# Two pairs of PSUM banks in turn for the output projection of an attention and FFN layer

**Trace summary.** The page is one execution under the profiler, slowest core; times in us unless marked ns, Lnnn a source line. Parts: engine busy times, 40 slices in busy tenths (PEclk is TensorE's granted clock), DMA queues, the critical chain, the costliest instruction groups (busy, mean ns, idle before and its releaser), DMA issues.

```text
span 4313.2 us, 30432 instructions; the slowest of 8 cores (4301.5 to 4313.2 us)
## 1 busy us (share of the span) xinstructions
PE 1917.3 (44%) x6809; PEld 705.8 (16%) x6864; DVE 2631.2 (61%) x4870; ACT 1138.6 (26%) x1936; POOL 54.0 (1%) x104
## 2 busy tenths in 40 slices
PE   1544443445534454444455544444444444444444
PEld 0211111112111111111111231111111111111111
DVE  2275674674756736567373206777777777777776
ACT  4332331323313323233232342111111111111111
POOL 0000000000000000000000000000000000000000
PEclk9855556556565565655656756666666666666666
DMA  2001001010010001101003430000000000000000
GB/s 84 30 30 44 22 30 37 30 44 15 30 41 25 29 30 33 35 21 34 29 27 114 134 110 10 5 10 11 10 12 11 12 10 12 13 10 10 10 10 5
DMA packets 49103, 131.56 MB, mean 31 GB/s; under 512 B 8610, under 2 KB 16930, under 8 KB 48803
## 3 DMA queue, kind: packets, MB, share of 16 engines
q1 hardware_dynamic: 39012, 95.51, 7.5%
q0 software_dynamic: 9920, 34.09, 2.0%
HBM read 95.50 MB, written 34.08 MB: 30 GB/s over the span
## 4 chain that ended last, share of the span: by engine, by line
DVE 52%; PE 22%; issue 9%; ACT 9%; DMA 6%; DVEq 1%; ACTq 0%; SPq 0%; POOLq 0%
PE psO L625 3%; PE psA L486 2%; PE psB L486 2%; DVE qbmF L153 2%; DVE quF L177 2%; DVE qcAF L220 2%; DVE qcBF L195 2%; DVE qcBF L213 2%; DVE qcAF L204 2%; DVE quE L177 2%; DVE qcA L220 2%; PE psC L592 2%; DVE qcA L204 2%; DVE qcB L195 2%; DVE qcB L213 2%
## 5 line engine op out<-in xcount | busy, mean ns | idle before, releaser
L625 PE MATMUL psO<-PT,vaug 128*65 128x512 bf16 x576 | 360.1, 625 | 320.2 <-DVE PT L618 254.9
L1015 PE MATMUL psO<-wdqT,hqT_t 128*128 128x512 bf16 x688 | 299.1, 609 | 83.2 <-ACT hqT_t L1004 68.9
L609 ACT ACTIVATE PT<-psC,nb 128x512 bf16<-128x512 f32 x320 | 219.5, 686 | 377.5 <-PE psC L592 377.2
L618 DVE TENSOR_TENSOR PT<-PT,mskb 128x512 bf16<-128x512 bf16 x192 | 79.3, 423 | 360.7 <-ACT PT L609 360.3
L996 PE MATMUL psT<-idn_b,hqb 128*128 128x128 bf16 x352 | 44.9, 263 | 416.1 <-DVE qbmF L153 367.4
L177 DVE TENSOR_TENSOR quE<-qxs,qr 128x1024 f32<-128x1024 f32 (+1 forms) x68 | 81.2, 1194 | 230.8 <-ACT qxs L156 228.9
L975 PE MATMUL psT<-idn_b,xqb 128*128 128x128 bf16 x128 | 16.2, 305 | 455.1 <-DVE xqb L243 455.1
L486 PE MATMUL psA<-wqkvp,xlT 128*128 128x384 bf16 x512 | 105.1, 353 | 212.1 <-DVE wqkvp L475 212.1
L592 PE MATMUL psC<-QTr,KTr 64*128 64x512 bf16 x320 | 193.0, 603 | 10.7 <-ACT KTr L574 10.7
L609 ACT ACTIVATE PT<-psD,nb 128x512 bf16<-128x512 f32 x256 | 175.7, 686 | 80.2 <-PE psD L592 79.7
L592 PE MATMUL psD<-QTr,KTr 64*128 64x512 bf16 x320 | 194.8, 609 | 0.0
(11 more groups left out here) (165 smaller groups left out, 4373.9 us busy)
## 6 DMA issues: line engine op xcount, KB each, us to landing
wstg<-wqkv SPq DMA_DIRECT2D x8, 1536.0 KB, 9.6
wfE<-wg SPq DMA_DIRECT2D x22, 512.0 KB, 4.1
wfE<-wu SPq DMA_DIRECT2D x22, 512.0 KB, 3.8
x_a<-x SPq DMA_DIRECT2D x16, 512.0 KB, 3.5
wfE<-wd SPq DMA_DIRECT2D x16, 512.0 KB, 4.0
x_c<-x SPq DMA_DIRECT2D x16, 512.0 KB, 3.9
xscr<-x1b POOLq DMA_DIRECT2D x16, 512.0 KB, 2.9
x_t<-xscr SPq DMA_DIRECT2D x16, 512.0 KB, 3.9
```

The lines of the kernel that those rows point to most:

```text
L609: c.activation(PT[:, kcp % 4, :], ps[:], AFT.Exp, bias=nb12.ap(), scale=0.125)),
L625: return te.matmul(av_banks[abk], vaug.ap()[:, kcp, hh, :], PT[:, kcp % 4, :], start=(kcp == 0), stop=(kcp == nkc - 1), skip_group_check=True)
L1015: ins = te.matmul(psO[:, nh * 512:(nh + 1) * 512], hqT_t.ap()[:, j, :], wdqT.ap()[:, j, nh * 512:(nh + 1) * 512], start=(j == 0), stop=(j ...
```

**Timings so far.**

- time, median of 2 runs: 4316.7 us (4311.85 to 4321.55)
- the profiled execution's own time: 4314.75 us
- its span (the profiled core, first to last instruction): 4313.2 us
- cores: 4301.5 to 4313.2 us, granted clock 0.618 to 0.621
- busy PE, DVE, ACT: 1917.3, 2631.2, 1138.6 us
- stage C, first matmul to last small operation: about 2325 to 2425 us
- granted TensorE clock in stage C: 1.00 from 2331 us on

**Task.**

```python
def _L0_attn_ref(x, Wq, bq, Wk, bk, Wv, bv, Wo, bo):
    ...
    attended = jnp.einsum('bnqk,bnkd->bnqd', attn, v)
    attended = jnp.transpose(attended, (0, 2, 1, 3)).reshape(b, s, H * L)
    return attended @ Wo + bo

def _L0_ffn_ref(x, w_gate, w_up, w_down):
    ...   # fp4_linear quantizes both operands in blocks of 16
    gate = fp4_linear(x, w_gate)
    y = fp4_linear(x, w_up)
    h = jax.nn.silu(gate) * y
    return fp4_linear(h, w_down)

x = L0_attn_x                                   # (8, 2048, 1024) float32
x = x + _L0_attn_ref(_layernorm(x, axis=-1), ...)
x = x + _L0_ffn_ref(_layernorm(x, axis=-1), ...)
return x
```

**Patch.** Tiles alternate between two pairs of banks: even tiles use the two halves of `psO`, odd tiles `psA` and `psB`. The matmuls of tile t wait for the add of tile t-2 and no longer for that of t-1. As the pair `psA`, `psB` is not one tensor, the add over 1024 columns becomes two adds over 512, for all tiles.

```diff
+        obank = [(psO.ap()[:, 0:512], psO.ap()[:, 512:1024]),
+                 (psA.ap()[:], psB.ap()[:])]
         for t in range(NT):
             r = t % 2
+            ob0, ob1 = obank[t % 2]
...
-            def omm(te, t=t):
+            def omm(te, t=t, ob0=ob0, ob1=ob1):
                 ins = None
-                for nh in range(2):
+                for nh, ob in ((0, ob0), (1, ob1)):
                     for pr in range(NP):
-                        te.matmul(psO[:, nh * 512:(nh + 1) * 512],
+                        te.matmul(ob,
                                   attnT.ap()[:, pr, t * 128:(t + 1) * 128],
                                   wos.ap()[:, pr, nh * 512:(nh + 1) * 512],
                                   start=(pr == 0), stop=False)
...
-            if t >= 1:
-                waits.append((sDVE, epiC[t - 1]))
+            if t >= 2:
+                waits.append((sDVE, epiC[t - 2]))
             pm = sch.add("tensor", omm, waits=waits, inc=sPE)
             epw = [(sPE, pm), (sXC[r], wxd)]
...
-            epiC[t] = sch.add("vector", (lambda v, t=t, r=r: v.tensor_tensor(
-                x1b[r][:], x_c[r][:], psO[:], Alu.add)), waits=epw, inc=sDVE)
+
+            def epi(v, t=t, r=r, ob0=ob0, ob1=ob1):
+                v.tensor_tensor(x1b[r].ap()[:, 0:512], x_c[r].ap()[:, 0:512],
+                                ob0, Alu.add)
+                return v.tensor_tensor(x1b[r].ap()[:, 512:1024],
+                                       x_c[r].ap()[:, 512:1024], ob1, Alu.add)
+            epiC[t] = sch.add("vector", epi, waits=epw, inc=sDVE)
```

More of the change, by code:

```diff
@@ L772, in omm @@
                                   start=(pr == 0), stop=False)
-                    ins = te.matmul(psO[:, nh * 512:(nh + 1) * 512],
-                                    ones1.ap(),
+                    ins = te.matmul(ob, ones1.ap(),
                                     bos.ap()[:, nh * 512:(nh + 1) * 512],
```

**Forecast.** Stage C was taken as bound by a loop between TensorE's matmuls and VectorE's add. Removing 15 x 1.60 = 24 us of waits, less about 1 us, gave some 22 us: 4294 us, 8 times in 10 between 4285 and 4307.

**Effect.** Run time went down by 0.6%.

| | before | after |
|---|---|---|
| time, median | 4313.76 us (10 runs, 4310.36 to 4330.7) | 4288.61 us (11 runs, 4286.26 to 4306.57) |
| profiled execution: time, span | 4314.75, 4313.2 us (core 2) | 4286.71, 4285.2 us (core 4) |
| first to last add of stage C | 89.4 us on all 8 cores | 64.6 us on six cores, 67.0 and 67.7 us on cores 0 and 1 |

The ratio of the times is 0.994, with a 95% interval of 0.9925 to 0.9955: 19 to 32 us faster, within 2%.

What follows compares the result with a forecast made beforehand.

Steps and rivals of the forecast that it cites:

- The wait that the change removes: Stage C: TensorE idles 1.60 us in each of 15 later tiles waiting for the add; removing this gains at most 24 us.
- The length of a tile: Stage C after the change: a tile costs TensorE's own 5.97 - 1.60 = 4.37 us, if nothing else is slower.
- the split adds and the first loads: Stage C: together they take about 1 us off the gain of 24 us, leaving some 22 us.
- The order of the limits: Stage C, per tile: TensorE 4.37 us, then the x_c load 4.05 us, then VectorE's own work about 3.7 us.
- the load of the residual tile: Stage C's x_c load: about 8.1 us for two tiles, 4.05 a tile; 5 us to landing would make it 4.6.
- The strongest danger: Stage C: loads and stores slow one another until the period nears 6 us, plus split add's cost: about 4318 us.
- the split of the add: Stage C, VectorE: splitting the add might put 0.1 us on its own work of about 3.7 us a tile.

**Why the prediction was right.**

**The wait that the change removes is the whole gain.** The forecast said that TensorE idles 1.60 us in each of 15 tiles waiting for the add of the tile before, 24 us in all, and that a second pair of PSUM banks takes this away. Measured: the time fell from 4313.76 to 4288.61 us, 25.2 us, and the distance from the first to the last add of stage C, the output projection, from 89.4 to 64.6 us, 24.8 us, on the profiled cores. TensorE's idle time before the matmuls into `psA` is 0.1 us. With the old wait put back and the banks and the split add kept, the kernel took 4325.94 us. With the banks alternating, one add and the old wait it took 4313.92 us, 1.0006 of before; with the same and the new wait, 4290.99 us, 0.9942 of before. So the main cause is the dropped wait, and other banks are only what makes it safe to drop. The Trainium skill, page "Perfetto Trace Analysis", section "Optimizing Tensor Performance", advises to rotate independent groups of matmuls through different PSUM banks so that an evacuation overlaps the next group's matmuls; the traces agree, and show that the overlap and not the rotation pays.

**The length of a tile was 0.07 us too long.** The forecast took 5.97 - 1.60 = 4.37 us for TensorE's own work; it measured 4.30 us. In the trace before, the tile's last matmul starts at 2343.11 us and ends 0.39 us later with nothing behind it; where other matmuls follow, they start 0.32 us after such a matmul. This makes 1 us in 15 tiles. Another 1 us was taken off for the split adds and the first loads, which cost nothing on the path, and 24 - 1 was put down as some 22. The forecast time of 4294 us also started from a median of 4316.7 us from 2 runs, which 10 runs put at 4313.76 us: of the 5.4 us between forecast and result 2.9 us are that start and 2.5 us the gain (22.7 forecast, 25.2 measured).

**The order of the limits was right, their distance smaller than forecast.** The forecast named the load of the residual tile as next, at 4.05 us a tile. In the profile after, two adds that waited for it and use the same buffer came 8.18 us apart on the profiled core, 4.09 us a tile; on cores 0 and 1 they waited 8.5 and 9.1 us in all, and the stage took 67.0 and 67.7 us instead of 64.6, up to 4.5 us a tile. Without the bias matmuls, 9.6 us less for TensorE, the stage was still 64.3 to 65.1 us long on six cores, because the load's loop took 4.29 us a tile at that pace (8.58 us for two tiles on core 3, where a load took 4.1 us to land in the median). With the loads issued a tile earlier as well it fell to 59.4 us, VectorE's own 3.86 us a tile. So after the change TensorE at 4.30 us a tile bounds the stage on six cores and the load's loop on two, and the load's loop lies between 4.09 us and above 4.30 us.

**The strongest danger came true in small part, and a larger one was overlooked.** The forecast had loads and stores slowing one another until the period is near 6 us again. They moved 236 GB/s instead of 171, the median time to landing was 3.6 us against 3.9 before on the profiled cores, and the period was 4.30 us. On cores 0 and 1 a load took 4.2 and 4.4 us in the median against 3.7 and 3.6 before, and the stage was 2.4 and 3.1 us longer than on the others; there the load did get longer, as the forecast feared. Cores 6 and 7 had 4.2 us too and kept 64.6 us.

The larger danger was in a term that the forecast priced at 0.1 us a tile, the split of the add. It does cost VectorE only 0.06 us a tile (0.9 us in 15). But the split add alone, on one pair of banks and with the old wait, made the kernel 11.5 us slower (4323.16 against 4311.68 us), not 1 us. TensorE then idled 1.68 us a tile in place of 1.60, and once 2.03 us; the granted clock went back and forth between 1.00 and 0.50, with a mean of 0.88 to 0.91 in the stage where it had been 1.00; and the same eight matmuls took up to 3.34 us where they took 1.89. The dropped wait hides this, since TensorE no longer waits for adds: the clock is 1.00 after the change. Against a kernel with the split add and the old wait the dropped wait is worth about 35 us (1.0022 and 0.994 of the kernel before), of which 25 us are left as gain over the kernel before. That the split did no harm was luck as far as the forecast goes: it read the clock's 1.00 as given and did not ask what holds it up. The Trainium skill, page "TensorE: Matmul & The Clock Gate", section "A second HAM failure mode: psum-queue depth-cycling", tells of short pauses between groups of matmuls that let the clock go up and down, in a kernel that cycles through PSUM banks. The traces agree as to the pauses. They also show that a second pair of banks isn't needed for it: the clock fell with one pair and 1.68 us of idle time a tile, and held with two pairs and no wait for adds.

**What stays open.** Two things differ when the add is split: 0.08 us more idle time in every tile, and one idle time of 2.03 us, since the third tile's add came some 0.4 us late on every core. In the kernel before a pause of 0.46 us stands in the same tile, behind the add and before the sum, where TensorE doesn't wait for it. On 12 of the 16 cores of the two kernels with the split add and the old wait the clock first fell right behind the 2.03 us, on the other 4 three tiles later; it then fell again and again with 1.68 us of idle time only. Whether it would have begun without the one longer pause was not tried. With 1.60 us a tile and no longer idle time this alternation came on none of the 16 cores of the kernel before and of the kernel with two pairs of banks, one add and the old wait. On two cores of the latter, in one execution, the clock went to 0.81 and stayed there; what brings that about is open too.

**What to carry to other kernels.**

Where two engines hand one buffer back and forth, a second buffer is worth the idle time of the slower engine per round, as the groups' idle column shows it; then list the other loops of the round (here 4.30, about 4.1 to 4.3 and 3.86 us), since the next one can lie right behind. Where TensorE idles in every round and the granted clock is still 1.00, a small lengthening of the loop can cost far more than itself, as 1 us of VectorE's work cost 11.5 us here: ask for the clock of the stage after every such edit.

**What was not expected of the hardware.**

- A VectorE add over 128x1024 float32 with one operand in PSUM takes 1.22 us; as two adds over 512 columns it keeps VectorE busy 0.06 us longer a tile. With the old wait this edit, which also made one add 0.4 us late, lowered TensorE's mean granted clock over the stage from 1.00 to between 0.88 and 0.91, and lengthened the stage from 89.4 us to between 98.7 and 102.2 us.
- The clock went up and down in step with the tiles: 0.50 for some 3 us in every second tile on core 0 with the old wait and the split add, with eight matmuls in 3.16 and 1.89 us by turns.
- There is a second kind of low clock, steady and in between: 0.81 from one moment to the end of the stage, with eight matmuls in 2.26 us, on cores 0 and 1 in two of the eight profiles. A mean of 0.87 to 0.91 over a stage can be either kind; only short stretches tell them apart.
- A stage at a lower clock can be the shorter one. Without the bias matmuls cores 0 and 1 took 62.4 and 62.2 us at a mean granted clock of 0.88 and 0.90, and the other six, which waited longer for loads, 64.3 to 65.1 us at 0.99 to 1.00. At 0.81 TensorE was busy in 35.94 of 36.5 us on core 0; why the loads held these two cores less the runs don't show.
